# A fused Mamba-style scan between two feed-forward layers: the gate product in place, two buffers for the scaled tiles, and another timetable for the feed-forward pieces

**Trace summary.** One profiled execution on the slowest core, in us unless ns is written; L12 is line 12 of the kernel. 1 busy time (PEld: TensorE's weight loads), 2 busy tenths in 40 slices (PEclk: granted clock), 3 DMA queues, 4 the chain that ended last, 5 costly groups with the idle time before them and its releaser, 6 DMA issues. The chain is left out here.

```text
span 4500.7 us, 52081 instructions
## 1 busy us (share of the span) xinstructions
PE 4104.4 (91%) x16640; PEld 2265.5 (50%) x16640; DVE 3866.1 (86%) x4705; ACT 3254.9 (72%) x5314; POOL 3484.2 (77%) x2314
## 2 busy tenths in 40 slices
PE   5889999999999999999999999999999999999976
PEld 2454555554555555555555555555555555555543
DVE  1888888898889898889888898898888998888883
ACT  3677777777777777777777777777777777777763
POOL 1878888788788788887788787887788787787782
PEclk9899999999999999999999999999999999999978
DMA  1444544544444544444544444544444544444442
GB/s 56 97 103 112 113 108 97 117 113 111 112 109 97 117 112 111 112 105 101 117 111 111 112 105 102 117 111 110 113 102 103 117 113 110 113 103 101 110 109 54
DMA packets 183890, 477.79 MB, mean 106 GB/s; under 512 B 18561, under 2 KB 18817, under 8 KB 183234
## 3 DMA queue, kind: packets, MB, share of 16 engines
q0 software_dynamic: 73728, 268.47, 31.6%
q1 hardware_dynamic: 109890, 205.99, 14.4%
HBM read 171.35 MB, written 34.60 MB: 46 GB/s over the span
## 5 line engine op out<-in xcount | busy, mean ns | idle before, releaser
L419 POOL TENSOR_TENSOR dbx<-u,b_all 128x2048 f32<-128x2048 f32 x512 | 2433.8, 4754 | 0.1
L461 ACT ACTIVATE dec<-dt,neg_a 128x512 f32<-128x512 f32 x2048 | 1411.1, 691 | 938.4 <-DVE h L590 932.4
L590 DVE TENSOR_TENSOR_SCAN h<-dec,state,dbx 128x512 f32<-128x512 f32 x1536 | 1912.8, 1272 | 113.4 <-ACT dec L461 109.1
L698 PEld LDWEIGHTS h_tok<-eye,h 128*128 128x128 f32 x8192 | 999.0, 142 | 1419.6 <-issue 715.2
L698 PE MATMUL h_tok<-eye,h 128*128 128x128 f32 x8192 | 1268.9, 279 | 310.5 <-ACT weighed L534 306.8
L746 PE MATMUL ring<-mixed,w_k 128*128 128x512 f32 x2048 | 983.7, 599 | 17.6 <-DVE mixed L645 17.6
L746 PE MATMUL ring<-w_v,key 128*128 128x512 f32 x2048 | 986.9, 593 | 0.0
L746 PE MATMUL ring<-w_r,mixed 128*128 128x512 f32 x2048 | 977.3, 593 | 0.0
L608 DVE SCALAR_TENSOR_TENSOR xs<-h_tok,bc_tok,xs 128x512 f32<-128x512 f32 x1024 | 757.6, 740 | 214.4 <-PE h_tok L698 210.3
L427 POOL DMA_DIRECT2D xs<-weighed x512 | 479.9, 937 | 376.5 <-ACT weighed L534 230.6
L534 ACT ACTIVATE weighed<-h_tok,bc_tok 128x512 f32<-128x512 f32 x1024 | 690.0, 674 | 4.4 <-PE h_tok L698 3.6
(11 more groups left out here) (46 smaller groups left out, 2057.9 us busy)
## 6 DMA issues: line engine op xcount, KB each, us to landing
xs<-weighed POOLq DMA_DIRECT2D x512, 512.0 KB, 4.8
b_all<-scratch_b SPq DMA_DIRECT2D x512, 256.0 KB, 3.3
xs<-in_x SPq DMA_DIRECT2D x32, 1024.0 KB, 7.6
out_y<-xs SPq DMA_DIRECT2D x32, 1024.0 KB, 8.2
w_k<-in_wk_t SPq DMA_DIRECT2D x1, 1024.0 KB
w_r<-in_wr_t SPq DMA_DIRECT2D x1, 1024.0 KB
w_v<-in_wv_t SPq DMA_DIRECT2D x1, 1024.0 KB
scratch_b<-bc_t SPq DMA_DIRECT2D x64, 16.0 KB
```

Of the source, the lines that this page charges most:

```text
L419: pool.tensor_tensor(dbx[:, (N * j + n) % DBX_DEEP], u[:], b_n, ALU.mult).then_inc(dbx_ready, 1)
L461: act.activation(dec[:, unit % 2], dt[:, j % 2, g], ACT.Exp, scale=neg_a[:, g, n:n + 1]).then_inc(dec_ready, 1)
L590: dve.tensor_tensor_scan(h[:, (N * j + n) % H_DEEP, g], dec[:, unit % 2], dbx[:, (N * j + n) % DBX_DEEP, g], 0.0 if j % PER_BATCH == 0 els ...
L698: ins = pe.transpose(h_tok[:, q % 2, g * P:(g + 1) * P], h[:, (N * j + m) % H_DEEP, g, t * P:(t + 1) * P], eye[:])
```

**Starting point.**

| quantity | value |
|---|---|
| time, median of 3 runs | 4500.9 us (4500.15 to 4501.49) |
| the profiled execution: its time, its span | 4502.55 us, 4500.7 us |
| mean granted TensorE clock | 0.982 |
| TensorE matmul (PE) busy | 4104.4 us (91%) |
| VectorE (DVE) busy | 3866.1 us (86%) |
| GpSimd (POOL) busy | 3484.2 us (77%) |
| ScalarE (ACT) busy | 3254.9 us (72%) |
| accumulating DMA of `weighed`, 512 of 512 KB | median 4.8 us from issue to landing |
| store of `out_y`, 32 of 1024 KB | median 8.2 us |

**Reference program.**

```python
x = x + 0.5 * ffn(layernorm(x), W_r, W_k, W_v, mu_r, mu_k)
x = x + ssm(layernorm(x), x_proj_w, x_proj_b, dt_proj_w, dt_proj_b, A_log)
x = x + 0.5 * ffn(layernorm(x), W_r, W_k, W_v, mu_r, mu_k)

def ffn(x, W_r, W_k, W_v, mu_r, mu_k):
    x_prev = concatenate([zeros, x[:, :-1]], axis=1)
    xr = mu_r * x + (1.0 - mu_r) * x_prev
    xk = mu_k * x + (1.0 - mu_k) * x_prev
    r = sigmoid(xr @ W_r.T)
    return r * (square(relu(xk @ W_k.T)) @ W_v.T)

def ssm(x, ...):
    dt_r, Bm, C = split(x @ x_proj_w.T + x_proj_b, [64, 80])
    dt = softplus(dt_r @ dt_proj_w.T + dt_proj_b)
    dA = exp(dt * -exp(A_log))          # 16 states per channel
    dBX = (dt * x) * Bm
    h = scan(h[t] = dA[t] * h[t-1] + dBX[t])
    return sum over the 16 states of h * C
```

**Change tried.** The product of gate and value is written over `gate` and `gated` is dropped. The wait for the adds of the layer before moves from VectorE's product to ScalarE's tanh. `weighed` becomes 2 buffers of 3 tiles, where it was 3 buffers of 2. `SPLIT` is 16 and there are 16 states, so `tiles_on_vector` is always 2: which tile goes to which engine stays as it was, and the third tile of a buffer is not used. `WEIGH_LATER` goes from 7 to 6, so that ScalarE scales a tile one phase earlier in its list, before one `dec` that was ahead of it. `STORE_AT` goes from 5 to 6, and `SOFTPLUS_LATER` from 2 to 1. `ORDER` and `PE_COST` are changed, and the limits on how many operations one phase of the timetable holds. The edits that only pass the new counts along are left out of the diff.

```diff
-W_DEEP = 3
+W_DEEP = 2
 PER_BATCH = 4
 WEIGHTS_LOADED = 16 * 11
 AHEAD = 1
 SUM_LATER = 6
-WEIGH_LATER = 7
+WEIGH_LATER = 6
 BEGUN_LATER = 4
-STORE_AT = 5
+STORE_AT = 6
 LOAD_AT = 6
 LN_LATER = 11
-ON_VECTOR = 2
-WEIGHED = 2
 PHASES = 4 * N
@@ -44,22 +42,36 @@
-ORDER = (some("K1", 0, 0, 1, 2, 3) + some("R1", 0, 0, 1, 2, 3)
-         + some("V1", 0, 0) + some("T2", 2, 0) + some("V1", 0, 1) + some("T2", 2, 1) + some("V1", 0, 2)
-         + some("T2", 2, 2, 3) + some("V1", 0, 3)
+ORDER = (some("K1", 0, 0, 1, 2, 3)
+         + some("R1", 0, 0, 1, 2)
+         + some("V1", 0, 0)
+         + some("R1", 0, 3)
+         + some("T2", 2, 0, 1, 2)
+         + some("V1", 0, 1, 2)
+         + some("T2", 2, 3)
+         + some("V1", 0, 3)
          + some("K2", 2, 0, 1, 2, 3)
-         + some("R2", 2, 0) + some("Z", 0, 0, 1, 2, 3) + some("R2", 2, 1) + some("P", 0, 0) + some("R2", 2, 2)
-         + some("C", 0, 0) + some("D", 0, 0, 1, 2, 3) + some("R2", 2, 3)
-         + some("T1", -1, 0) + some("V2", 2, 0) + some("T1", -1, 1) + some("V2", 2, 1)
-         + some("T1", -1, 2) + some("V2", 2, 2) + some("T1", -1, 3) + some("V2", 2, 3))
-
-
-PE_COST = {"T": 0.8, "Z": 0.5, "C": 0.3}
+         + some("R2", 2, 0)
+         + some("Z", 0, 0, 1, 2, 3)
+         + some("R2", 2, 1)
+         + some("P", 0, 0)
+         + some("R2", 2, 2)
+         + some("C", 0, 0)
+         + some("D", 0, 0, 1, 2, 3)
+         + some("V2", 2, 0)
+         + some("R2", 2, 3)
+         + some("T1", -1, 0)
+         + some("V2", 2, 1)
+         + some("T1", -1, 1, 2, 3)
+         + some("V2", 2, 2, 3))
+
+
+PE_COST = {"T": 0.5, "Z": 0.7, "C": 0.3, "V": 0.7, "D": 0.8}
 PE_STEPS = {"T": 1, "Z": 1, "K": DG, "R": DG, "V": DG, "P": DG, "C": 1, "D": 1}
 ACT_STEPS = {"T": 2, "Z": 1, "K": 2, "R": 1, "V": 0, "P": 2, "C": 1, "D": 1}
 LATER = dict(T=0, Z=1, K=1, R=1, V=0, P=1, C=0, D=1, mix=1)
-SOFTPLUS_LATER = 2
+SOFTPLUS_LATER = 1
 STATS_SLOT = 10
 KIND = {"1": 0, "2": 1, "Z": 2}
 LAGS = range(-1, 4)
@@ -67,7 +79,28 @@
-TILES = (0, 2, 1, 3)
+SPLIT = 16
+
+
+def tiles_on_vector(m):
+    return 2 if m < SPLIT else 1
+
+
+def tile_of(unit):
+    m, q = divmod(unit, TT)
+    return (0, 2, 1, 3)[q] if m < SPLIT else q
+
+
+def on_vector(unit):
+    return tile_of(unit) < tiles_on_vector(unit // TT)
+
+
+SUMS, WEIGHED = (sum(on_vector(u) == own for u in range(4 * N)) for own in (True, False))
+
+
+def read_of(unit):
+
+    return sum(on_vector(u) == on_vector(unit) for u in range(unit + 1))
 
...
-    def place(table, at, *what, most=2):
+    def place(table, at, *what, most=3):
...
-            at = place(act, at, "N" + kind, 0, s, most=3)
+            at = place(act, at, "N" + kind, 0, s, most=2)
...
-        gated = sb("gated", [P, 2, D])
...
-        weighed = sb("weighed", [P, W_DEEP, 2, D])
+        weighed = sb("weighed", [P, W_DEEP, TT - 1, D])
...
                 pool.wait_ge(*read_through(it, j, "V" + which, t))
-                pool.tensor_tensor(xs[:, j % RING, t], xs[:, j % RING, t], gated[:, t % 2], ALU.add).then_inc(
+                pool.tensor_tensor(xs[:, j % RING, t], xs[:, j % RING, t], gate[:, t], ALU.add).then_inc(
                     x_added, 1)
...
                 elif what == "R":
 
+                    if (at := after(TT * (ffn_number(KIND[piece[1]], j) - 1) + k + 1)) is not None:
+                        act.wait_ge(x_added, at)
                     act.activation(gate[:, k], src, ACT.Tanh, scale=0.5).then_inc(free, 1)
...
                 if k >= W_DEEP:
                     act.wait_ge(landed, 16 * (k - W_DEEP + 1))
-                act.activation(weighed[:, k % W_DEEP, t - ON_VECTOR], h_tok[:, q % 2], ACT.Copy,
+                act.activation(weighed[:, k % W_DEEP, t - 1], h_tok[:, unit % 2], ACT.Copy,
                                scale=bc_tok[:, j % 2, t, N + m:N + m + 1]).then_inc(weighed_done, 1)
...
-                    if (phase - WEIGH_LATER) % 2 == 1:
+                    if not on_vector((phase - WEIGH_LATER) % PHASES):
                         if phase >= WEIGH_LATER and it.has(1):
                             weigh(it, it.i - 1, phase - WEIGH_LATER)
...
-                if (at := after(TT * ffn_number(KIND[which], j) + k - 1)) is not None:
-                    dve.wait_ge(x_added, at)
-                dve.scalar_tensor_tensor(out=gated[:, k % 2], in0=gate[:, k], scalar=1.0, in1=ring[:, b],
+                dve.scalar_tensor_tensor(out=gate[:, k], in0=gate[:, k], scalar=1.0, in1=ring[:, b],
                                          op0=ALU.add, op1=ALU.mult).then_inc(done[b], 1)
```

More of the change, by code:

```diff
@@ L421, in accumulate @@
             def accumulate(j, m):
-                k = N * j + m
-                pool.wait_ge(weighed_done, WEIGHED * (k + 1))
+                k, first = N * j + m, tiles_on_vector(m)
+                pool.wait_ge(weighed_done, WEIGHED * j + read_of(TT * m + TT - 1))
+                if m == SPLIT and m > 0:
+                    pool.wait_ge(summed, SUMS * j + read_of(TT * m - 2))
                 if k > 0:
                     pool.wait_ge(landed, 16 * k)
-                pool.dma_start(xs[:, j % RING, 2:4], weighed[:, k % W_DEEP], accum_op=ALU.add).then_inc(landed, 16)
+                pool.dma_start(xs[:, j % RING, first:TT], weighed[:, k % W_DEEP, first - 1:TT - 1],
+                               accum_op=ALU.add).then_inc(landed, 16)
             def body(it):
@@ L490, in read_bank @@
                     if what == "C":
-                        if (at := after(ON_VECTOR * N * (j - 1))) is not None:
+                        if (at := after(SUMS * (j - 1))) is not None:
                             act.wait_ge(summed, at)
@@ L524, in weigh @@
             def weigh(it, j, unit):
-                m, q = divmod(unit, TT)
-                k, t = N * j + m, TILES[q]
-                if unit == 1:
+                m, t = unit // TT, tile_of(unit)
+                k = N * j + m
+                if read_of(unit) == 1:
                     act.wait_ge(*read_through(it, j, "C", 0))
@@ L595, in sum_column @@
             def sum_column(it, j, unit):
-                m, q = divmod(unit, TT)
-                t, number = TILES[q], ON_VECTOR * (N * j + m) + q // 2
+                m, t = unit // TT, tile_of(unit)
                 if unit == 0:
@@ L606, in sum_column @@
                 if m > 0:
-                    dve.wait_ge(summed, number - ON_VECTOR + 1)
+                    dve.wait_ge(summed, SUMS * j + read_of(TT * (m - 1) + 2 * t))
                 dve.scalar_tensor_tensor(
-                    out=xs[:, j % RING, t], in0=h_tok[:, q % 2], scalar=bc_tok[:, j % 2, t, N + m:N + m + 1],
+                    out=xs[:, j % RING, t], in0=h_tok[:, unit % 2], scalar=bc_tok[:, j % 2, t, N + m:N + m + 1],
                     in1=xs[:, j % RING, t], op0=ALU.mult, op1=ALU.add).then_inc(summed, 1)
@@ L616, in statistics @@
                 if step == 0 and kind == 1:
-                    dve.wait_ge(summed, ON_VECTOR * N * (j + 1))
-                if step == ON_VECTOR and kind == 1:
+                    dve.wait_ge(summed, SUMS * (j + 1))
+                if step == tiles_on_vector(N - 1) and kind == 1:
                     dve.wait_ge(landed, 16 * N * (j + 1))
@@ L666, in body @@
                         scan(it, it.i - 1, n, unit)
-                    if (phase - SUM_LATER) % 2 == 0:
+                    if on_vector((phase - SUM_LATER) % PHASES):
                         if phase >= SUM_LATER and it.has(1):
@@ L688, in turn_h @@
             def turn_h(it, j, unit):
[L690 to L696, removed]
+                m, t = unit // TT, tile_of(unit)
+                if t == 0:
+                    pe.wait_ge(scanned, DG * (N * j + m + 1))
+                before, old = (j, unit - 2) if unit >= 2 else (j - 1, unit - 2 + PHASES)
+                if before >= 0 and on_vector(old):
+                    pe.wait_ge(summed, SUMS * before + read_of(old))
+                if before >= 0 and not on_vector(old):
+                    pe.wait_ge(weighed_done, WEIGHED * before + read_of(old))
                 for g in range(DG):
-                    ins = pe.transpose(h_tok[:, q % 2, g * P:(g + 1) * P],
+                    ins = pe.transpose(h_tok[:, unit % 2, g * P:(g + 1) * P],
                                        h[:, (N * j + m) % H_DEEP, g, t * P:(t + 1) * P], eye[:])
```

**Predicted.** The prediction took TensorE and VectorE to bound the steady state in turns, and summed 4501 - 90 (earlier scaling) - 10 (timetable) + 5 (later store) + 20 (two buffers) = 4426 us, range 4340 to 4515.

**Effect.** The kernel after took 4300.76 us (4299.79 to 4302.64) beside 4501.08 us for the kernel before in the same comparison. The profiled execution spans 4298.0 us, 202.7 us less than that of before.

What follows compares the result with a forecast made beforehand.

Steps and rivals of the forecast that it cites:

- the earlier scaling: ScalarE scaling a tile one phase earlier: removes some 0.5 us of each of 358 TensorE waits, 180 us; 90 us gained.
- the new timetable: Feed-forward pieces: V denser where VectorE bounds, K and R thinner where TensorE does; 10 us gained.
- TensorE and VectorE take turns in bounding the kernel: Steady state: one slice has VectorE full and TensorE at 12.54 of 16 us, the next has TensorE full.
- ScalarE's new waits for the turned tile: ScalarE will at times wait for TensorE, but VectorE needs the following turn anyway; given nothing.
- The three transposes in a row: In the new timetable: they bring bursts of mixing, counted within its 10 us gained.
- The two buffers: `weighed`: about a fifth of GpSimd's 115.2 us of DMA waits reaches ScalarE and stops its decays; 20 us lost.
- its case for the other side: Nearly all 115.2 us of DMA waits stop ScalarE, earlier scaling pays at most 60 us: about 4555 us; slower, 0.18.
- The gate in place and the later store: Gate product written in place moves only waits that were already short; the later store, 5 us lost.

**Why the prediction was wrong.**

**The main cause.** The kernel is 200 us faster because the earlier scaling and the new timetable work together. With both put into the kernel before, and nothing else, it took 4306.7 us against 4501 us. The timetable alone gave 4417.7 us and the earlier scaling alone 4538.5 us, so 147 of the 194 us are an interaction, of which the clock explains at most 57 us. The sum of the prediction had no such term: it added 90 us for the one and 10 us for the other. The direction was right, and so was the observation that TensorE and VectorE take turns in bounding the kernel; the time, 4426 us with a range of 4340 to 4515, was not.

**The failed step: that ScalarE's new waits for the turned tile cost nothing.** The prediction said that VectorE needs the following turn anyway. The first half of its argument held: with the scaling moved alone, TensorE's waits for it fell from 306.8 to 49.5 us. But ScalarE's list is strictly in order, and a scaling that waits for TensorE holds up the decays behind it. ScalarE's wait for the turn rose from 3.6 to 328.4 us, VectorE's wait for a decay from 150.6 to 272.8 us, and TensorE ended up waiting 148.9 us for VectorE's sums instead of 2.9 us. The 90 us gained were in fact 37 us lost. Part of the loss is the clock. Between 300 and 4050 us of the span it fell 34 times, where in the kernel before it never fell. After TensorE idled 1.44 and 2.21 us in one such stretch, its granted clock was at 0.50 (1.2 GHz) for more than 3 us, where four instructions of 128x512 took 3.12 us against 1.88 us; the mean granted clock of that run was 0.969 against 0.982. (1 - 0.969) x 4534.5 less (1 - 0.982) x 4500.7 is 60 us of clock, an upper estimate of what this cost, since TensorE was not busy all the time. The Trainium skill, in "TensorE: Matmul & The Clock Gate", section "HAM oscillation — how this bites in real kernels", describes idle gaps in a loop that pull the clock down to half every time round. This trace agrees in kind: the drop shown stands behind waits and goes to 0.50, and such drops come again in most iterations.

**The mis-sized step: the new timetable, put at 10 us.** Alone it gained 84 us, and with the earlier scaling 232 us (4538.5 to 4306.7). The prediction had the direction: the V pieces, the value matmuls of the feed-forward layers, are dealt out more densely where VectorE bounds. It did not count what that saves. Every phase of the timetable carries a scan of 1267 ns, and half of them a sum of 727 ns, so fewer phases in a stage that is already full of mixes take load off VectorE just there. With the new order and V at full cost in place of 0.7 (and Z, transposes of the scan layer's input, at 0.3 in place of 0.7), `timetable()` gives the two V stretches 26 phases in place of 22. Four phases of 1267 ns and half of 727 ns are 6.5 us, an estimate; the stretches took 55.2 us per iteration, against 49.0 us with the whole timetable in the same kernel and 49.1 us in the kernel after, where the K stages gave back only 0.5 us. That VectorE's load is the reason was not tried apart from the distances between the pieces, which change with it.

The three transposes in a row were taken for a burst that costs. With the old order, cheap V pieces and the earlier scaling, TensorE waited 147.6 us for mixes, 117.0 us of it at the start of K2 (the key matmuls of the second layer), and the kernel took 4493.2 us; with the new order these waits are 28.5 to 30.0 us. With the late scaling the old order had 17.6 us of them and with the earlier scaling alone 82.5 us, so in the old order they come with the earlier scaling. In the old order the last two transposes stand together in front of the last V piece before K2; in the new order one of them does, and the three in a row come two V pieces earlier. So fewer mixes are left for the end. That this is why the waits fell is argued from the order and was not tried alone. Neither half of the timetable is enough: the new order with V at full cost took 4452.1 us. Both halves lack some clock as well, with a mean of 0.968 and 0.975 beside 0.979 for the whole.

**Why the earlier scaling pays there.** With the late scaling, the new timetable left TensorE waiting 186.9 us for it, and moving it forward brought that to 40.9 us. ScalarE's wait for the turn rose to only 96.4 us, not 328.4 us, and VectorE's wait for decays from 94.3 to 139.6 us, not to 272.8 us. The kernel went from 4399.4 to 4300.8 us. That these rises are smaller than with the old timetable was measured; why ScalarE meets TensorE's turns so much better no run shows by itself, and it stays open.

**A rival of my own that fell: the softplus.** The stop of 3.95 us in front of a decay stood right behind ScalarE's softplus and its table load. With the earlier scaling alone and the softplus moved one phase, away from a scaling, the kernel took 4527.2 us (4538.5 without the move), and VectorE's waits for decays stayed at 269.8 us. The place of the softplus was not the cause.

**The two buffers.** The prediction charged 20 us, and nearly 115 us in its case for the other side. ScalarE did wait 181.7 us for the DMA, more than feared, but a third buffer took 168.6 us of these waits away and gained some 6 us (4295.0 against 4300.8 us), which the intervals of the two ratios do not tell from nothing: ScalarE waited 104.5 us longer for scans instead. It is the earlier scaling that meets the DMA: with two buffers and the late scaling ScalarE waited 42.3 us for it. A wait on an engine that is idle 24% of the span was slack.

**The gate in place and the later store.** The prediction charged 5 us, for the store. Kernels that differ mainly by these two edits were 12 us apart in the other direction with the earlier scaling (4306.7 with the old, 4295.0 us with the new, both with three buffers; the intervals of the ratios overlap a little). With the late scaling they were 18 us apart the same way (4417.7 and 4399.4 us, the second with two buffers), and there the intervals do not overlap. The median landing of the 1 MB store fell from 8.3 to 5.7 us and that of the load from 7.5 to 5.6 us. The order of the two is no reason: in both kernels the load is issued within 0.9 us after the store has landed. Which of the two edits brings the gain was not tried.

The Trainium skill says in "Perfetto Trace Analysis", section "Optimization Strategy", that a kernel whose most-contended engine changes over time can gain by interleaving those regimes. The two traces are in line with it: the change deals the same pieces out otherwise, and TensorE's idle time in 1200 us of steady state fell from 78 to 23 us.

**What to carry to other kernels.**

In a pipeline of engines that each work a fixed list in order, price a move by what it puts behind a wait, not only by the wait that it removes: every instruction behind the moved one inherits its wait. Parts of such a timetable do not add, so two parts that one run shows as -84 and +37 us may be worth -194 us together; test them together before one is thrown away. Weigh the pieces by what the engine that bounds their stage has to do in it, and look for waits at the start of a stage whose last inputs are made just ahead of it (here the mixes in front of K2).

**What the runs showed of the hardware.**

With the earlier scaling alone, TensorE's clock fell to 0.50 after two waits of 1.44 and 2.21 us with matmuls between them. It was back at 1.00 some 5 us after the first matmul behind the second wait (2148.87, full again from 2154).

A store and a load of 1 MB, one after the other, landed in medians of 8.2 and 7.6 us in the kernel before and in 5.7 us each in the kernel after. In the one iteration of each looked at, the load was issued at 1210.86 us behind a store from 1202.44, and at 1164.52 us behind a store from 1158.75. In the kernel before, a 256 KB load of `b_all` was issued at 1207.62 us, while that store was under way; in the kernel after, none was. That this load is what slowed the store is a guess that no run tests.
